# DLRM tower on one core: two lookups a unit placed one subtile earlier, a new head and end, and one lookup of units 3 and 5 done by gathers

### What is the reference?

```python
e = jnp.stack([tbl_0[ids[:, 0]], ..., tbl_25[ids[:, 25]]], axis=1)
combined = jnp.concatenate([dense_features[:, None, :], e], axis=1)
interactions = jnp.einsum('bnd,bmd->bnm', combined, combined)
z = jnp.concatenate([dense_features, interactions[:, _TRIU_I, _TRIU_J]], axis=1)
h = jnp.concatenate([z, r_dense_features], axis=1)
h = jnp.maximum(h @ W_top1 + b_top1, 0.0)      # 607 x 512
h = jnp.maximum(h @ W_top2 + b_top2, 0.0)      # 512 x 256
y = h @ W_top3                                 # 256 x 1
```

### What was edited?

The first two lookups of a unit (N0, N1) move to the end of the list of the subtile before, and the second half of the unit's lookups moves up by two accordingly. H4, H5, W stand at the start of an even subtile's list, and H6 after a pair of products and a lookup. In the head, the last three small tables are split one subtile later. In the end, H0 to H4 of unit 6 stand in LAST instead of AFTER. Units 3 and 5 leave out lookup L9: each of their subtiles gathers that table's rows by one more indirect DMA, and transposes them after t. SyncE loads hot_ids(1, 0) before the late tables, and the second part of hot_ids before a unit's store.

```diff
-EXTRA = list(range(NCOLD, NCOLD + LATE))
+SPARED = (3, 5)
...
-EVEN = "t L5 g0 g1 L6 g2 g3 L7 g4 g5 L8 g6 g7 T0 D L9 T1 H4 H5 W T2 H6".split()
-ODD = "t L0 g0 g1 L1 g2 g3 L2 g4 g5 L3 g6 g7 T0 H0 T1 L4 H1 T2 H2 H3".split()
-
-FIRST = "S0 S1 S2 L0 T0 S3 L1 S4 L2 T1 S5 L3 S6 T2 L4 S7 T3 L5 S8 D L6 S9 T4".split()
-SECOND = "L0 g0 g1 L1 g2 g3 L2 g4 g5 L3 g6 g7 T0 T1 L4 T2".split()
-THIRD = "t x L5 g0 g1 L6 g2 g3 L7 g4 g5 L8 g6 g7 T0 D L9 T1 T2 M".split()
-LAST = "t g0 g1 T0 g2 g3 T1 g4 g5 T2 g6 g7".split()
-AFTER = "t H0 g0 g1 g2 g3 H1 g4 g5 g6 g7 H2 H3 H4 H5 W X0 X1 X2 X3 H6 X4 X5 X6".split()
+EVEN = "t L7 H4 H5 W g0 g1 L8 H6 g2 g3 L9 g4 g5 T0 g6 g7 D N0 T1 N1 T2".split()
+ODD = "t L2 g0 g1 L3 g2 g3 L4 g4 g5 L5 g6 g7 T0 H0 T1 L6 H1 T2 H2 H3".split()
+
+FIRST = "S0 S1 S2 L0 T0 S3 L1 S4 L2 T1 S5 L3 S6 T2 L4 T3 L5 D L6 T4".split()
+SECOND = "L0 g0 g1 S7 L1 g2 g3 S8 L2 g4 g5 S9 L3 g6 g7 L4 T0 L5 T1 L6 T2".split()
+THIRD = "t x L7 g0 g1 L8 g2 g3 L9 g4 g5 T0 g6 g7 D N0 T1 N1 T2 M".split()
+LAST = "t g0 g1 g2 g3 T0 g4 g5 g6 g7 H0 T1 H1 H2 H3 T2 H4".split()
+AFTER = "t H5 W g0 g1 g2 g3 g4 g5 g6 g7 H6 X0 X1 X2 X3 X4 X5 X6".split()
...
+def extra(j):
+
+    u = j // 2
+    return list(range(NCOLD, NCOLD + LATE)) if u == 0 else [NCOLD + LATE - 1] if u in SPARED else []
...
-              "L": ("L", u + j % 2), "H": ("H", layers), "W": ("W", layers), "X": ("H", nu - 1)}
+              "L": ("L", u + j % 2), "N": ("L", u + 1), "H": ("H", layers), "W": ("W", layers), "X": ("H", nu - 1)}
         for x in step:
             kind, at = of[x[0]]
+            if x[0] == "N" and at == nu or x == "L9" and at in SPARED:
+                continue
             out.append((kind, at, NB - 1 if x == "t" else NB if x == "x" else int(x[1:] or 0)))
+            if x == "t" and at // 2 in SPARED:
+                out.append(("T", at, NB))
...
-    last_lookup = [EARLY - 1] + [NHOT - 1] * (NU - 1)
+    last_lookup = [EARLY - 1] + [NHOT - 2 if u in SPARED else NHOT - 1 for u in range(1, NU)]
...
             load_dense(0)
+            load_hot_ids(1, 0)
             for t in range(EARLY, NHOT):
                 load_table(sp, t)
-            load_hot_ids(1, 0)
             load_dense(1)
...
                 if u > 0:
                     load_dense(u + 1)
+                if u + 2 < NU:
+                    load_hot_ids(u + 2, 1)
                 store(u)
                 load(u)
-                if u + 2 < NU:
-                    load_hot_ids(u + 2, 1)
...
-                if j < 2:
-                    for f in EXTRA:
-                        gather(j, f, HOT[EARLY + f - NCOLD], rows_loaded[j][NB])
+                earlier = [i for i in range(j % 2, j, 2) if extra(i)]
+                if extra(j) and earlier:
+                    pool.wait_ge(turned_ready, turned_no[earlier[-1], NB] + 1)
+                for f in extra(j):
+                    gather(j, f, HOT[EARLY + f - NCOLD], rows_loaded[j % 2][NB])
...
-            for t in range(NHOT):
-                make_onehot(t)
-                split(t)
+            for m in range(NHOT):
+                make_onehot(m)
+                if m < EARLY:
+                    split(m)
             for kind, at, k in work:
                 if kind == "L" and NHOT <= lookup_no["L", at, k] + 2 < len(lookups):
-                    make_onehot(lookup_no["L", at, k] + 2)
+                    m = lookup_no["L", at, k] + 2
+                    make_onehot(m)
+
+                    if m - NHOT - 1 in range(LATE):
+                        split(EARLY + m - NHOT - 1)
```

More of the change, by code:

```diff
@@ L353, in transposes @@
             def transposes(j, k):
-                n, batch = turned_no[j, k], EXTRA if k == NB else BATCHES[k]
-                pe.wait_ge(rows_loaded[j % 2][k], 16 * len(batch) * (j // 2 + 1))
+                n, batch = turned_no[j, k], extra(j) if k == NB else BATCHES[k]
+                batches = [extra(i) if k == NB else batch for i in range(j % 2, j + 1, 2)]
+                pe.wait_ge(rows_loaded[j % 2][k], 16 * sum(len(b) for b in batches))
                 if n > 1:
@@ L575, in take_turned @@
                 if k == NB:
-                    first, count = 1 + NCOLD + EARLY, LATE
+                    first, count = 1 + extra(j)[0] + EARLY, len(extra(j))
                 act.wait_ge(turned_ready, n + 1)
```

### What did one profiled run look like?

The page is one execution under the profiler, slowest core; times in us unless marked ns, Lnnn a source line. Parts: engine busy times, 40 slices in busy tenths (PEclk is TensorE's granted clock), DMA queues, the critical chain, the costliest instruction groups (busy, mean ns, idle before and its releaser), DMA issues.

```text
span 374.8 us, 13340 instructions
## 1 busy us (share of the span) xinstructions
PE 334.8 (89%) x6058; PEld 305.7 (82%) x6058; DVE 207.4 (55%) x197; ACT 183.9 (49%) x258; POOL 257.8 (69%) x281
## 2 busy tenths in 40 slices
PE   0577698989998999989998999989999899978897
PEld 0576598887898899979997999979898899966796
DVE  1896798862683755837386563845575563500000
ACT  4589336544537254544536354463545455465132
POOL 6777777777777777777777777777777777730330
PEclk9999699999999999999999999999999999998999
DMA  7999455356216542346225362256225342153310
GB/s 201 252 249 267 150 176 187 116 154 194 88 53 205 148 129 68 132 139 209 58 68 197 88 200 68 78 189 187 86 69 194 89 129 69 56 188 98 91 21 3
DMA packets 30792, 50.05 MB, mean 134 GB/s; under 512 B 18388, under 2 KB 20464, under 8 KB 30737
## 3 DMA queue, kind: packets, MB, share of 16 engines
q1 hardware_dynamic: 21372, 30.16, 25.8%
q0 software_dynamic: 8768, 17.37, 16.8%
q10 hardware_dynamic: 596, 1.68, 1.5%
HBM read 38.68 MB, written 10.49 MB: 131 GB/s over the span
## 4 chain that ended last, share of the span: by engine, by line
PE 78%; DMA 9%; DVE 5%; SPq 3%; issue 2%; ACT 2%; DVEq 0%
PE sums L372 19%; PE sums L374 17%; PE quads L391 13%; PE sums L411 10%; DMA hot_ids<-ids_by_unit 7%; PE sums L422 7%; PE turned L360 7%; PE sums L402 3%; DVE onehot L527 3%; SPq L261 2%; DMA gram_scratch<-gram 1%; PE sums L437 1%; ACT h L612 1%; DVE weighed L538 1%; DMA z<-gram_scratch 1%
## 5 line engine op out<-in xcount | busy, mean ns | idle before, releaser
L324 POOL DMA_INDIRECT rows<-table,all_ids x262 | 250.0, 954 | 80.6 <-issue 78.9
L527 DVE TENSOR_TENSOR onehot<-hot_ids,numbers 125x1024 fp32r<-125x1024 int32 x154 | 180.9, 1217 | 104.3 <-PE sums L374 70.8
L372 PE MATMUL sums<-onehot,hot_hi 125*128 125x256 f32 x616 | 160.9, 299 | 21.4 <-DVE hot_lo L512 17.1
L374 PE MATMUL sums<-onehot,hot_lo 125*128 125x256 f32 x616 | 152.8, 285 | 0.0
L372 PEld LDWEIGHTS sums<-onehot,hot_hi 125*128 125x128 f32 x616 | 118.8, 193 | 24.5 <-issue 18.0
L374 PEld LDWEIGHTS sums<-onehot,hot_lo 125*128 125x128 f32 x616 | 119.1, 193 | 0.0
L595 ACT ACTIVATE feats<-sums 128x256 f32<-128x256 f32 x77 | 53.5, 695 | 97.1 <-PE sums L374 93.1
L578 ACT ACTIVATE feats<-turned 128x512 f32<-128x512 f32 (+1 forms) x66 | 78.9, 1213 | 16.1 <-PE turned L360 15.8
L391 PE MATMUL quads<-feats 128*27 128x27 f32 x4096 | 56.2, 194 | 5.2 <-issue 2.9
L391 PEld LDWEIGHTS quads<-feats 128*27 128x27 f32 x4096 | 45.6, 106 | 18.0 <-issue 6.7
L411 PE MATMUL sums<-z,w 117*128 117x256 f32 (+1 forms) x192 | 44.3, 366 | 0.5 <-DMA z<-gram_scratch 0.5
(11 more groups left out here) (45 smaller groups left out, 89.0 us busy)
## 6 DMA issues: line engine op xcount, KB each, us to landing
hot_ids<-ids_by_unit SPq DMA_DIRECT2D x15, 640.0 KB
gram_scratch<-gram SPq DMA_DIRECT2D x7, 864.0 KB
rows<-table,all_ids POOLq DMA_INDIRECT x262, 7.4
gram_scratch<-gram SPq DMA_DIRECT2D x7, 416.0 KB
z<-gram_scratch SPq DMA_DIRECT2D x84, 29.2 KB
feats<-table SPq DMA_DIRECT2D x4, 448.0 KB
w<-table SPq DMA_DIRECT2D x3, 448.0 KB
dense_t<-dense_by_dim SPq DMA_DIRECT2D x8, 128.0 KB, 2.5
```

Source lines behind the costliest of these rows:

```text
L324: nc.gpsimd.indirect_dma_start(out=rows[:, j % 2, f, :], out_offset=None, in_=tables[t], in_offset=bass.IndirectOffsetOnAxis(ap=all_ids[:, ...
L372: nc.tensor.matmul(sums[:, n % SB, 0:UNIT], hot_hi[0:TP, t, chunk, :], pick, start=(chunk == 0), stop=False)
L374: last = nc.tensor.matmul(sums[:, n % SB, 0:UNIT], hot_lo[0:TP, t, chunk, :], pick, start=False, stop=(chunk == NCH - 1))
L527: nc.vector.tensor_tensor(onehot[0:TP, (2 * m + c2) % OB, :, :], hot_ids[0:TP, t, :].unsqueeze(1).to_broadcast([TP, HC, UNIT]), numbers[0: ...
```

### What were the times without the change?

| what | before |
|---|---|
| median of three runs | 375.48 us |
| the profiled execution's own time | 376.66 us |
| its span in the trace | 374.8 us |
| TensorE (PE) busy | 334.8 us, 89% |
| VectorE (DVE) busy | 207.4 us, 55% |
| ScalarE (ACT) busy | 183.9 us, 49% |
| GpSimd (POOL) busy | 257.8 us, 69% |
| PE share of the chain that ended last | 78% |

### Did it help?

The edit hardly moved the run time (+0.49%).

The kernel became slightly slower: 379.17 us against 377.47 us, medians of 20 runs each taken side by side. The ratio is 1.0049 with a 95% interval of 1.0027 to 1.0071; one of the change's twenty runs, 383.33 us, fell in a slower state and is left out of it. (The 375.48 us ahead are the median of the first three of the runs of before.) The profiled execution took 377.54 us with a span of 375.7; the span before was 374.8.

The account below looks back on a forecast made before the run. PE was taken to bound the kernel (334.8 us of work in a 374.8 us span). With 14 plus 3 us saved, 17 added at worst, less overlap, 2 to 3 us off gave 372.8 us, within 367 to 379, 8 times in 10.

Parts of the forecast that it names:

- the body and the head win about 10 us net: Up to unit 6's store: some 14 us saved on PE, less 4 us of waits for z in the units between.
- 14 us of gains: On PE: weighing waits 6.8 us, the head's one-hot wait about 4, two lookups less four transposes 3; together some 14.
- 4 us of short waits for z: Units between: 17.5 us from products to H0 against 18 or more for z, 0.7 us in each of six units.
- the 6.8 us of waits for the weighing: Third layer, six units: these waits vanish with H6 behind a pair of products and a lookup, saving 6.8 us.
- z of unit 6 comes 17.5 us behind the products of subtile 13, and PE stands for some 9 us: At H0 in LAST: about 8.5 us of other work fills z's 17.5 us, so PE stands still some 9 us.
- the gathers end before their rows are wanted: GpSimd's four more gathers, 1.25 us each, end before the last batches are wanted.
- 3 us of short waits in the old end go: In the end, short waits of the old order disappear, saving an estimated 3 us.
- 4 us more go behind the last products, for the last store and load: Behind the last products, H0 to H4 no longer cover the last store and load of z: 4 us lost.
- 14 and 3 saved and 17 added: Whole-kernel sum: 14 us plus 3 us of old-end waits saved, against 17 us added at worst by z.
- overlap with other work: The two waits for z partly overlap other work; with this taken off, 2 to 3 us off were expected.
- The strongest way to a slower time, about 380 us: z later in every unit, behind gathers and hot_ids loads: six units wait 2 us each, end keeps 13; about 380 us.
- The two spared lookups, 3 us: On PE, two lookups of 1.9 us each go, less four added transposes, saving 3 us.

### Why was the prediction wrong?

**The main cause.** The new end, in which the layers H0 to H4 of unit 6 stand ahead of the last subtile's last transposes and of its products, gives back what the rest of the change wins. With the old end put back and everything else changed the kernel took 371.87 us, 1.4% less than before (0.9864); with the new end alone on the kernel before it took 380.52 us, 1.2% more (1.0115); both together took 0.5% more (1.0049). The two ratios multiply to 0.998; the 0.7% between that and the 1.0049 measured, some 2.7 us, fits what the two do to each other: the changed body has taken away the work that covered the way of z, and PE then stands for z for 5.8 us, with the lower clock behind it. The intervals of the two single runs are wide (0.981 to 0.992 and 1.005 to 1.018), so this product is consistent with that and no proof of it; the run with the wait filled, below, is the test.

**That the body and the head win about 10 us net: right in sum, wrong in parts.** The prediction had 14 us of gains less 4 us of short waits for z. By the store of unit 6, 4.07 us earlier with 6.3 us more work done, it was 10.4; that the sums meet is luck. The waits for z in the units between didn't come at all: the profile has one wait for z, in the end. PE took longer to get there than the prediction's 17.5 us: behind the products of subtile 11 it reached H0 after 18.3 us (279.85 to 298.17). The head won 6.0 us instead of 4, although a batch of rows came 2.7 us late there: at the store of unit 1, 0.3 us later than before, the same 6.3 us of work were already done. But the 6.8 us of waits for the weighing weren't won in full. From the store of unit 1 to that of unit 6 it is 210.0 us (113.06 to 323.10) where it was 214.4 (112.76 to 327.17), so 4.4 us were won where five weighing waits of 1.13 and two lookups less their transposes made some 9. Nearly all of it came in the two stretches between stores that hold one lookup less, 3.5 and 2.0 us (from 43.6 to 40.1 and from 43.0 to 41.0); the other three together became 1.1 us longer, though each had lost its weighing wait. Between the stores of units 5 and 6, for one, it is 42.5 us both before and after: PE's busy time is 41.9 us there instead of 41.2. In the other two PE waits 1.0 us for ScalarE's copies ahead of an added transpose of a spared lookup (at 158.8 and 243.2). What made up the rest of that difference was not tried.

**That z of unit 6 comes 17.5 us behind the products of subtile 13, and PE stands for some 9 us: right in sum.** z came 17.7 us behind; PE stood 5.8 us at H0, and 3.9 us more in three pieces among the transposes and products ahead of it. But this wait isn't the price by itself: with the old end put back PE stood 5.6 us for gathered rows instead, and used z at the same time (340.2 against 339.7). The price is what the order leaves to be done behind z: 36.0 us instead of 30.1 before and 29.3 with the old end.

**That the gathers end before their rows are wanted: not so in the old end.** The four more gathers, 1.25 us each, put GpSimd's last gather at 336.2 (332.2 before); the 5.6 us that PE stood with the old end were for these rows. With the change they fell behind the wait for z and cost nothing that shows.

**That 3 us of short waits in the old end go: wrong.** Between the products of subtile 13 and the end of the last products PE stopped for 5.9 us in short pieces (0.90, 1.30, 1.69 and 1.97), besides the wait for z; in the same part of the old order it was 4.2 (1.27, 1.44, 1.22 and 0.24), besides the wait for the weighing.

**That 4 us more go behind the last products, for the last store and load: wrong.** PE did not wait for that z at all. The 5.9 us by which more follows z (36.0 against 30.1) have three other parts, which the prediction didn't name. The first is the granted clock. It fell shortly ahead of the wait for z, behind the three short pieces in which PE stood 3.9 us, and stayed at 0.50 (1.2 GHz) from 335 to 345, through the 5.8 us of wait and behind it: six z matmuls took 2.93 us instead of 1.46. With twelve useless matmuls in that wait the clock stayed at 1.00, 2.8 us less followed z, and the kernel took 0.9969 of the time of before instead of 1.0049. The Trainium skill (TensorE: Matmul & The Clock Gate, What's actually happening) says that the clock has these two levels and follows how busy PE was of late; the stretches agree, 0.50 through the idle piece and 1.00 with it filled.

The second part is the order itself: three groups of transposes now stand behind z, 1.3 us. The third is the clock again. In the row of 256 products of the last subtile PE stopped for 2 us, in the changed kernel (1.97) as with the new end alone (2.12). That stop is not a price by itself, since these products, with their stops, took 4.4 us, and 4.5 in the old order without the H1 between them. But behind it the clock was 0.70 from 360 to 365, where it was 1.00 before, and H0 to H3 of the last unit's first subtile took 5.3 us instead of 3.6: 1.7 us. 2.8, 1.3 and 1.7 make 5.8 of the 5.9 us. With H5 placed between the products they stopped for 0.5 us twice, the clock stayed at 1.00, and the same four groups took 3.7 us. That the stop makes the clock fall is likely, but not shown: with z by two queues a stop of 2.17 us was not followed by a fall. Why the products stop isn't shown either; the profile names nothing that they waited for.

**The step that failed.** The prediction's own terms, 14 and 3 saved and 17 added, made zero. Of these, 14 - 4 = 10 us won up to the store of unit 6 were 10.4, and 9 + 4 - 3 = 10 us lost behind it were 11.3. It then took off 2 to 3 us because the waits for z would "overlap with other work", and no row stood behind that: at H0 in LAST nothing is left that PE may do, since every engine keeps the order of one list. PE did nothing from 333.9 to 339.7, and at the lower clock behind the wait 2.8 us more were lost. Without that sentence the forecast would have been no change, and the measured 1.0049 lies 0.5% from it. That the term for the last z, 4 us, was replaced by the two falls of the clock, 4.5 us, is chance. Of the 6.4 us between the predicted 372.8 and the measured 379.17, 2.0 are the kernel before itself, which took 375.48 us in its first three runs and 377.47 in twenty.

**The strongest way to a slower time, about 380 us: near in number, wrong in mechanism.** It was to come from waits of 2 us for z in each of six units, and no unit between showed one.

**The two spared lookups, 3 us: not measured by themselves.** No run put them back alone. By the rows the prediction read, a lookup takes 2.07 us (314.62 to 316.69), not 1.9, which hardly moves the term. The two waits of 1.0 us ahead of their added transposes are to be taken off it.

### What carries over to other kernels?

Where engines walk through one fixed list, an order is priced by what stands behind the latest arrival: the waits of two orders can be alike (5.8 us for z and 5.6 for rows here), and the one that has done its other work ahead of the arrival wins. A faster body uncovers a latency in the end that hid behind the work now moved away, so the end of such a kernel is to be laid out again from the store that it waits for. And where listed terms add to zero, a discount for overlap needs a row that names the work which overlaps.

### What did the runs show of the hardware that was not expected?

The wait in one piece cost twice: 5.8 us of idle PE were followed by about 2.8 us of loss at the lower clock (0.50), and 5.4 us of matmuls whose results are thrown away won about 0.8% (0.9969 against 1.0049). SyncE's queue needs about 0.82 us for the issue of one z load (9.79 us for twelve, 4.90 for six), and twelve of these issues are more than half of the 16.6 us from the store to z. 256 small product matmuls in a row stopped PE for about 2 us near their end in every kernel that had them so (1.97 us with the change, 2.12 with the new end alone, 2.17 with z by two queues, 2.06 with the filled wait), and in three of these four the granted clock behind the stop fell (0.66 to 0.70 from 360 to 365), for 1.7 us more. Rows of 128 stopped by very different amounts: 0.45 and 0.50 us with H5 between them, 1.22 and 0.24 in the kernel before, 1.69 in the change's subtile 14. So the length of the row does not explain the stop, and its cause stays open.
